# The first of two attention layers computed in column groups beside its gather, and a bitonic sort moved whole to the gather of the second layer

## The chip, the core and the metric

The kernel runs on one core of a Trainium2 chip, in fp32. The metric is device time in microseconds of the whole program, the median of several executions. One further execution was recorded by the hardware profiler, and all rows below come from it. The engines are PE (TensorE: matmuls, with the weight loads, PEld, kept apart), DVE (VectorE), ACT (ScalarE), POOL (GpSimd, which issues the indirect DMAs) and SP (SyncE, which issues most other DMAs).

## The reference

Four graph layers over 100000 nodes of 64 features and 25000 edges, each followed by a residual and a layer norm: a gated layer, two attention (GAT) layers with self loops, a cosine attention, and a message layer. Only the GAT pair matters here. `dst` is sorted, so the edges of one destination are neighbours in the list.

```python
def gat_layer(x, src, dst, W, a_s, a_d, b, concat):
    h = (x @ W).reshape(N, H, C)                 # H = 2 heads of C = 64
    alpha_s = jnp.einsum('nhc,hc->nh', h, a_s)
    alpha_d = jnp.einsum('nhc,hc->nh', h, a_d)
    logits = leaky_relu(alpha_s[src] + alpha_d[dst], 0.2)
    m = segment_max(logits, dst)
    e = exp(logits - m[dst])
    s = segment_sum(e, dst)
    out = segment_sum(h[src] * (e / s[dst])[:, :, None], dst)
    return (out.reshape(N, H * C) if concat else out.mean(axis=1)) + b
src, dst = concat([edge_index[0], loops]), concat([edge_index[1], loops])
h = gat_layer(x, src, dst, W1, ..., concat=True)
out = gat_layer(h, src, dst, W2, ..., concat=False)
```

The cosine layer after it aggregates by `src`, so the kernel sorts the edges by source: that is the sort this text speaks of.

## The kernel before

The 25000 edges stand as 125 partitions by 200 columns; eight columns are a chunk, so a pass over the edges has 25 chunks. The program is a row of blocks with a barrier between them. Within a block each engine has its own hand-written list of instructions, and the lists meet in semaphores; `v.link` lets DVE wait for its own last instruction. Nothing is reordered by a scheduler.

Two blocks matter. **The first GAT layer** (from here on att1) runs from 2097.0 to about 2881 us of the profiled execution, **the second** (att2) from 2881.0 to about 3683.

In att1 POOL issues 200 indirect DMAs (`gather`, L225), one for each column, which fetch the source rows `X1` into `edge_rows`. Beside it DVE runs the first part of a bitonic sort of 32768 pairs over 15 merges (`sort_dve`): an exchange step is seven DVE instructions (L954 to L960), a "turn" is a transpose on PE with two copies on DVE. `CUT` and `PARTS` divide the 120 exchanges, 15 direct steps and 14 turns: merges 1 to 13 run in att1 (91 exchanges), merges 14 and 15 (29 exchanges) in att2. After its part of the sort DVE computes the softmax over segments (`attention_dve`, with `carry_dve` taking values across partitions by two transposes on PE), weighs the rows (`weigh1`, two fifths of it on POOL), sums the rows of each segment with 64 scans of 200 columns for each head (`sum_rows_dve`, L859), and then goes over the 25 chunks: ten products and sums on DVE, eight transposes (L1398), eight matmuls by `heads_w` with three bias matmuls (L1408, L440) on PE, two copies of the turned rows (L1421) and six of the result (L1429, L1430) on ACT; SP loads the nodes' own rows `r_x1` and stores `H2`.

In att2 POOL gathers `H2` in 200 DMAs. DVE does its part of the sort and then begins the attention. SP waits for the end of the sort (`sort_store_sp`, `s_sorted` at 2), stores the pairs, and only then loads `edge_attr` for a projection, which PE and ACT do in pairs of chunks (L1129, L1134; 12 pairs and one chunk). PE comes to the transposes of the attention only after the projection, and DVE waits for them in `carry_dve` (L807 to L809).

Of the kernel before, what the change touches and what calls it, by code (L numbers as in the profile page):

```python
# [35 lines left out]
GROUPS = (0, 10, 18, 22, 24, 25)  # L36
# [78 lines left out]
def build(nc, x, src, dst, edge_attr, gate_w, gate_b, W1, as1, ad1, b1, W2, as2, ad2, b2, beta, Wl, bl, Wn, bn, out):  # L115
    ctx = ExitStack()
    with ctx:
# [38 lines left out]
        x_t = [sb(f"x_t{u}", [D + 1, NC * P]) for u in range(U)]  # L156
# [24 lines left out]
        PLACES = nc.dram_tensor("edge_places", [2, EDGES], I32).ap()  # L181
        EP = nc.dram_tensor("edge_projections", [EDGES, D], F32).ap()
# [548 lines left out]
        key, key_prev, key_next = plane("key"), plane("key_prev"), plane("key_next")  # L731
# [17 lines left out]
        crossings = {"dve": 0, "pe": 0}  # L749
# [31 lines left out]
        def transpose_pe(pe, frm, rows, cols):  # L781
            crossings["pe"] += 1
            pe.wait_ge(s_tin, crossings["pe"])
            pe.transpose(bank[0][0:cols, 0:rows], frm, ident[0:rows, 0:rows]).then_inc(s_tout, 1)  # L784

        def segments_dve(dve):

            dve.tensor_tensor(cont[:, :], key[:, :], key_prev[:, :], ALU.is_equal)
            dve.tensor_tensor(last[:, :], key[:, :], key_next[:, :], ALU.not_equal)
            v.link(dve.tensor_tensor(more[:, :], key[:, :], key_next[:, :], ALU.is_equal))  # L790
# [5 lines left out]
            v.link(dve.tensor_copy(pass_f_t[:, :], bank[0][:, 0:P]))  # L796
            dve.tensor_scalar(pen_f_t[:, :], pass_f_t[:, :], 1.0, -LOW, ALU.subtract, ALU.mult)
            transpose_dve(dve, dve.tensor_copy(cross_in[0:P, :], reach_r[:, 0:1].to_broadcast([P, 128])))
            v.link(dve.tensor_copy(pass_r_t[:, :], bank[0][:, 0:P]))
# [5 lines left out]
        def carry_dve(dve, ends, n, kind, to):  # L805

            transpose_dve(dve, dve.tensor_copy(cross_in[0:P, 0:n], ends))  # L807
            if kind == "hold":
                v.link(dve.memset(crossed[0:n, P:P + 1], 0.0))  # L809
                transpose_dve(dve, dve.tensor_tensor_scan(crossed[0:n, P - 1::-1], pass_r_t[0:n, ::-1], bank[0][0:n, P - 1::-1], 0.0, ALU.mult, ALU.add))  # L810
            else:
                first = LOW if kind == "max" else 0.0
                v.link(dve.memset(crossed[0:n, 0:1], first))
                transpose_dve(dve, dve.tensor_tensor_scan(
                    crossed[0:n, 1:P + 1], (pen_f_t if kind == "max" else pass_f_t)[0:n, :], bank[0][0:n, 0:P], first,
                    ALU.add if kind == "max" else ALU.mult, ALU.max if kind == "max" else ALU.add))
            v.link(dve.tensor_copy(to, bank[0][0:P, 0:n]))
# [78 lines left out]
        CUT = STEPS.index(("direct", SLOT_BITS - 1))  # L896
# [87 lines left out]
        s_idx, s_pre, s_deg, s_sd, s_ninit, s_places, s_placed = sems("s_idx s_pre s_deg s_sd s_ninit s_places s_placed")  # L984
# [9 lines left out]
        def order_dve(dve):  # L994
            dve.tensor_copy(key[:, :], key_i[:, :])
            dve.tensor_copy(key_prev[:, :], prev_i[:, :])
            v.link(dve.tensor_copy(key_next[:, :], next_i[:, :]))
            segments_dve(dve)

        def last_only(dve, to, tmp):  # L1000

            v.link(dve.tensor_scalar(tmp, more[:, :], float(FAR), None, ALU.mult))
            v.link(dve.tensor_tensor(tmp, key[:, :], tmp, ALU.add))
            v.link(dve.tensor_copy(to, tmp))

        with nc.Block() as block:
# [7 lines left out]
            def _(sp):  # L1014
                sp.wait_ge(s_pre, 1)
                load_order(sp, dst, s_idx)
# [6 lines left out]
            def _(dve):  # L1023
# [6 lines left out]
                dve.wait_ge(s_idx, 5 * 16)  # L1030
# [7 lines left out]
                v.link(dve.tensor_copy(heads[1][:, :], norm_place[:, :, 1].bitcast(I32)))  # L1038
                over_segments(dve, "hold", [norm_d[:, :], heads[1][:, :]])
# [158 lines left out]

        s0 = phase("gate", "tanh_in tanh centred squares var dev x1 turned turned_sb terms row", "stored")
# [126 lines left out]
        s1 = phase("att1", "gathered logits exps x turned turned_sb h2 row", "loaded stored")  # L1326
# [6 lines left out]

        def weigh1(eng, chain, at):

            chain.link(eng.tensor_tensor(vb[:, at, :], xa[:, at, 0:D], wide(heads[1][:, at]), ALU.mult))
            return eng.tensor_tensor(xa[:, at, 0:D], xa[:, at, 0:D], wide(heads[0][:, at]), ALU.mult)
# [11 lines left out]

        with nc.Block() as block:  # L1350
            @block.gpsimd
            def _(g):
                g.iota(gray_i[:, :], pattern=[[1, SF]], base=0, channel_multiplier=SF).then_inc(s_sio, 1)  # L1353
                gather(g, rows_of(0, W1ROW, PALL), X1, src_place_i_all, s1.gathered)
                g.wait_ge(s1.gathered, ALL)
                g.wait_ge(s1.exps, 1)
                weigh1(g, pool, GPSIMD_COLS).then_inc(s_shared, 1)

            @block.vector
            def _(dve):  # L1360
                sort_fill_dve(dve)
                sort_start_dve(dve)
                sort_dve(dve, PARTS[0], held[0], held[1])
                attention_dve(dve, s1, xa, D + 1)
                v.link(weigh1(dve, v, VECTOR_COLS))
                dve.wait_ge(s_shared, 1)
                sums = (xa[:, :, 0:D], vb)
                for h in range(H):
                    sum_rows_dve(dve, sums[h], carry_rows[h])

                def body(i, us):
                    for u in us:
                        dve.wait_ge(s1.loaded[u], ROWS_DONE * i + ROWS_DONE)
                        if not is_first(i):
                            dve.wait_ge(s1.turned, 2 * i - 1 + u)
                        for h in range(H):
                            tmp = (n_sq, n_in)[h][u][:, :, :]
                            v.link(dve.tensor_tensor(tmp, r_x1[u][:, :, 0:D], wide(chunk(selfs[h], i, u)), ALU.mult))
                            add_carry(dve, n_out[u][:, :, :], sums[h], carry_rows[h], i, u, n_c[u][:, :, :])
                            v.link(dve.tensor_tensor(tmp, tmp, n_out[u][:, :, :], ALU.add))  # L1380
                            done = dve.tensor_tensor(e_dup[u][:, :, h, :], tmp, wide(chunk(dens[h], i, u)), ALU.mult)
                        done.then_inc(s1.x, 1)
                pairs(nc.vector, ECH, body, v)

            @block.tensor
            def _(pe):
                sort_pe(pe, PARTS[0])
                attention_pe(pe)
                for _ in range(H):
                    carry_pe(pe, D, "sum")  # L1390

                def body(i, us):
                    for u in us:
                        pe.wait_ge(s1.x, turn(i, 1, 0, u, us))
                        if not is_first(i):
                            pe.wait_ge(s1.turned_sb, 2 * i - 1 + u)
                        for c in range(NC):
                            done = pe.transpose(bank[2 * u + c // 4][:, c % 4 * P:(c % 4 + 1) * P], e_dup[u][:, c, :, :].rearrange("p h f -> p (h f)"), ident[0:P, 0:P])  # L1398
                        done.then_inc(s1.turned, 1)
                    for u in us:  # L1400
                        pe.wait_ge(s1.turned_sb, turn(i, 1, 0, u, us))
                        if u or not is_first(i):
                            pe.wait_ge(s1.row, 2 * i + u)
                        for c in range(NC):
                            if c % 3 == 0:
                                cols = min(3, NC - c) * W2ROW
                                add_bias(pe, bank[4 + c // 3][0:P, 0:cols], h2_bias[:, 0:cols])
                            done = pe.matmul(h2_slot(c), turned_pair[u][c // 4][:, c % 4 * P:c % 4 * P + P], heads_w[:, :],  # L1408
                                             start=False, stop=c % 3 == 2 or c == NC - 1)
                        done.then_inc(s1.h2, 1)  # L1410
                pairs(nc.tensor, ECH, body)

            @block.scalar
            def _(act):
                attention_act(act, s1)

                def body(i, us):
                    for u in us:
                        act.wait_ge(s1.turned, turn(i, 1, 0, u, us))
                        for b in range(2):  # L1420
                            done = nc.scalar.copy(turned_pair[u][b], bank[2 * u + b][:, 0:NC // 2 * P])  # L1421
                        done.then_inc(s1.turned_sb, 1)
                    for u in us:
                        act.wait_ge(s1.h2, turn(i, 1, 0, u, us))
                        if not is_first(i):
                            act.wait_ge(s1.stored[u], ROWS_DONE * i)
                        for b, cols in enumerate((3, 3, 2)):
                            at = bank[4 + b][0:P, 0:cols * W2ROW]
                            nc.scalar.copy(own4[:, bass.ds((2 * i + u) * NC + 3 * b, cols), :], at.rearrange("p (c w) -> p c w", w=W2ROW)[:, :, 2 * D:W2ROW])  # L1429
                            done = nc.scalar.copy(flat(r_h2[u][:, 3 * b:3 * b + cols, :]), at)  # L1430
                        done.then_inc(s1.row, 1)
# [327 lines left out]
```

## Time and profile before

| what | value |
|---|---|
| median of 3 runs | 6351.11 us (6345.12 to 6362.34) |
| profiled execution | 6362.28 us, its span 6360.5 us |
| mean granted TensorE clock | 0.523 of full speed |
| busy: PE, PEld | 1449.4 us (23%), 1242.3 us (20%) |
| busy: DVE | 2455.9 us (39%) |
| busy: ACT | 960.8 us (15%) |
| busy: POOL | 2518.6 us (40%) |
| DMA | 394.76 MB, mean 62 GB/s |

The busy shares are means over blocks with different limits: no engine is busy half of the time. What a stage costs is read from stretches of the trace, and from the waits at their ends. The profiled execution is 11.2 us above the median of the runs.

### The profile page before, as it was taken

The numbers are of one execution on the slowest core, as the hardware profiler recorded it, in microseconds if no ns is written. First come the engines' busy times: TensorE is split into PE (matmuls) and PEld (weight loads), VectorE is DVE, ScalarE is ACT, GpSimd is POOL, SyncE is SP. The second block draws the span as 40 slices with busy tenths as digits, with TensorE's granted clock in tenths as the row PEclk, the third lists the DMA queues.
The fourth block names the chain that finished last, engine by engine and source line by source line (L and its number), as shares of the span: only waits on it lengthen the run. The fifth ranks groups of instructions, "written<-read, shape, count | busy, mean of one in ns | idle before, by whom it ended". The sixth has DMA issues, their size and how long they took to land. (4 is left out here: it accounts for less than half of the span.)

```text
span 6360.5 us, 34986 instructions
## 1 busy us (share of the span) xinstructions
PE 1449.4 (23%) x5413; PEld 1242.3 (20%) x5413; DVE 2455.9 (39%) x5060; ACT 960.8 (15%) x2420; POOL 2518.6 (40%) x2417
## 2 busy tenths in 40 slices
PE   1111101787763000271140000000000010043721
PEld 1000100687763000150030000000000010033521
DVE  3010000556668328973118820013485300025454
ACT  0000000454442000020010000012200000022411
POOL 6777777000000650006503067730006777720067
PEclk8555555555555555565555555555555555565655
DMA  2211000454431110022221322224400021133400
GB/s 48 47 44 33 22 17 17 144 156 142 138 119 35 36 22 0 27 87 55 57 74 45 102 65 53 51 72 132 126 0 17 22 44 38 36 85 114 119 22 18
DMA packets 247214, 394.76 MB, mean 62 GB/s; under 512 B 77572, under 2 KB 84982, under 8 KB 247162
## 3 DMA queue, kind: packets, MB, share of 16 engines
q1 hardware_dynamic: 170362, 322.94, 17.0%
q0 software_dynamic: 76800, 71.34, 5.7%
q14 instruction: 46, 0.38, 0.0%
q8 instruction: 6, 0.10, 0.0%
HBM read 185.11 MB, written 211.07 MB: 62 GB/s over the span
## 5 line engine op out<-in xcount | busy, mean ns | idle before, releaser
L570 PE MATMUL banks<-node_w,x_t 65*125 65x200 f32 x1600 | 559.9, 539 | 715.8 <-issue 714.1
L570 PEld LDWEIGHTS banks<-node_w,x_t 65*125 65x125 f32 x1600 | 511.7, 329 | 734.5 <-issue 728.9
L784 PE MATMUL banks<-ident,cross_in 125*2 125x125 f32 (+3 forms) x26 | 10.5, 405 | 2109.5 <-DVE cross_in L807 1477.3
L225 POOL DMA_INDIRECT edge_rows<-x_rows,src_i x400 | 381.6, 954 | 137.2 <-issue 127.7
L238 POOL DMA_INDIRECT out_dram<-n_out,scat_i x200 | 221.4, 1107 | 512.7 <-DVE n_out L1706 450.7
L516 DVE TENSOR_REDUCE n_var<-n_out 125x8 f32<-125x512 f32 x100 | 68.3, 683 | 915.7 <-issue 767.0
L784 PEld LDWEIGHTS banks<-ident,cross_in 125*2 125x2 f32 (+3 forms) x26 | 3.0, 117 | 2114.1 <-DVE cross_in L807 1480.0
L1353 POOL IOTA gray_i<- 128x256 int32 x1 | 0.3, 337 | 977.7 <-POOLq L1200 977.7
L225 POOL DMA_INDIRECT edge_rows<-h_rows,src_i x200 | 192.6, 963 | 396.1 <-POOLq L1350 332.4
L225 POOL DMA_INDIRECT edge_rows<-x_rows,key_i x200 | 196.4, 982 | 358.6 <-DMA norm_s<-sorted_pairs 295.1
L719 DVE TENSOR_REDUCE n_var<-n_sq 125x8 f32<-125x512 f32 x100 | 68.6, 686 | 697.8 <-ACT n_sq L704 628.1
L613 DVE TENSOR_REDUCE n_var<-n_sq 125x8 f32<-125x512 f32 x125 | 85.7, 686 | 612.1 <-ACT n_sq L627 373.6
L238 POOL DMA_INDIRECT x_rows<-r_x,src_scat_i x200 | 220.8, 1104 | 122.0 <-issue 62.4
L225 POOL DMA_INDIRECT edge_rows<-x_rows,dst_place_i x200 | 212.3, 1062 | 68.0 <-issue 68.0
L225 POOL DMA_INDIRECT tops<-norm_rows,src_i x200 | 208.6, 1043 | 73.2 <-issue 71.8
L238 POOL DMA_INDIRECT norm_rows<-edge_rows,scat_i x200 | 208.3, 1042 | 70.8 <-issue 70.8
L225 POOL DMA_INDIRECT edge_rows<-x_rows,norm_s x200 | 202.3, 1011 | 71.5 <-issue 71.5
L225 POOL DMA_INDIRECT edge_rows<-in_x_dram,dst_i x200 | 201.0, 1005 | 71.7 <-issue 71.7
L225 POOL DMA_INDIRECT edge_rows<-in_x_dram,src_i x200 | 192.6, 963 | 70.3 <-issue 63.1
L1348 POOL TENSOR_TENSOR edge_rows<-edge_rows,head 125x5120 f32<-125x5120 f32 x1 | 8.8, 8767 | 506.4 <-ACT head L1641 506.4
L627 ACT ACTIVATE n_sq<-r_x 125x512 f32<-125x512 f32 x125 | 78.6, 629 | 779.8 <-DMA r_x<-x_rows 557.6
L859 DVE TENSOR_TENSOR_SCAN edge_rows<-cont,edge_rows 125x200 f32<-125x200 f32 x384 | 186.2, 570 | 11.1 <-POOL edge_rows L1344 10.9
(331 smaller groups left out, 4965.5 us busy)
## 6 DMA issues: line engine op xcount, KB each, us to landing
h_rows<-r_h SPq DMA_DIRECT2D x125, 462.0 KB
x_rows<-r_x SPq DMA_DIRECT2D x125, 241.5 KB
x_rows<-r_x SPq DMA_DIRECT2D x125, 224.0 KB
r_x<-x_rows SPq DMA_DIRECT2D x125, 224.0 KB
x_rows<-n_out SPq DMA_DIRECT2D x125, 224.0 KB
n_in<-in_x_dram SPq DMA_DIRECT2D x100, 224.0 KB
n_c<-x_rows SPq DMA_DIRECT2D x100, 224.0 KB
out_dram<-n_out SPq DMA_DIRECT2D x100, 224.0 KB
```

The costliest lines, as they stand in the source:

```text
L225: g.indirect_dma_start(out=to[:, j, :] if len(to.shape) == 3 else to[:, j:j + 1], out_offset=None, in_=table, in_offset=bass.IndirectOffse ...
L238: g.indirect_dma_start(out=table, out_offset=bass.IndirectOffsetOnAxis(ap=idx[:, j:j + 1], axis=0), in_=frm[:, j, :] if len(frm.shape) == ...
L516: dve.tensor_reduce(n_var2[u][:, :], n_out[u][:, :, :], AX, ALU.add).then_inc(sn.var2, 1)
L570: done = pe.matmul(product[h][:, n // 2, n % 2, :], x_t[u][:, at:at + P], node_w[:, :], start=True, stop=True)
L613: dve.tensor_reduce(n_var[u][:, :], n_sq[u][:, :, :], AX, ALU.add).then_inc(sx3.var, 1)
L627: nc.scalar.activation(flat(n_sq[u][:, :, :]), flat(r_x2[u][:, :, :]), ACT.Square, scale=D ** -0.5).then_inc(sx3.squares, 1)
L719: dve.tensor_reduce(n_var[u][:, :], n_sq[u][:, :, :], AX, ALU.add).then_inc(so.var, 1)
L784: pe.transpose(bank[0][0:cols, 0:rows], frm, ident[0:rows, 0:rows]).then_inc(s_tout, 1)
L859: done = dve.tensor_tensor_scan(rows[:, :, f], cont[:, :], rows[:, :, f], 0.0, ALU.mult, ALU.add)
L1348: return eng.tensor_tensor(xc[:, at, :], xc[:, at, :], wide(heads[0][:, at]), ALU.mult)
L1353: g.iota(gray_i[:, :], pattern=[[1, SF]], base=0, channel_multiplier=SF).then_inc(s_sio, 1)
```

## The change

`CUT` becomes 0: att1 keeps only the start of the sort (the load of the pairs and two copies to `held`), and all 15 merges run in att2 beside the gather of `H2`.

Att1 is computed in four groups of columns, of 10, 8, 4 and 3 chunks (80, 64, 32 and 24 columns); `GROUPS` loses a boundary for that. The gather signals each group by a semaphore of its own (`s_got`). For a group DVE computes logits, a running maximum, the exponents' arguments (exp on ACT), the masses, the two weighings and 128 scans of running sums that start from the column before the group (`running_softmax`), then merges the node's own term (`merge_own`). For each chunk of the group ACT scales the node's own row for both heads (`own_chunk`, 16 activations), DVE makes two products and two sums, and PE and ACT turn and multiply as before. Each chunk's mixed rows `e_dup` are also stored to a new table `ED`. POOL weighs nothing in att1 any more. Segments that cross a partition are mended at the end: `ends_in` carries maxima and sums across partitions, POOL gathers the one row per partition from `ED`, it is mixed anew, run through PE, and scattered over `H2`.

Smaller: the order of the edges is compared in integers (three copies fewer in each of three blocks), the setup computes the columns of the first segment ends (nine small DVE instructions), some semaphores are shared by blocks, and the last group of the cosine block is 3 chunks in place of 2 and 1.

```diff
-GROUPS = (0, 10, 18, 22, 24, 25)
+GROUPS = (0, 10, 18, 22, 25)
...
-        CUT = STEPS.index(("direct", SLOT_BITS - 1))
+        CUT = 0
         PARTS = ((0, CUT), (CUT, len(STEPS)))
...
+        def running_softmax(dve, s, rows, at, n, sums, weigh):
...
+            for h in range(H):
+                done = dve.scalar_tensor_tensor(scales[:, h, c], scales[:, h, c], 0.0, pen_f[:, c], ALU.min, ALU.add)
+            done.then_inc(s.args, 1)
+            dve.wait_ge(s.exps, 2 * n + 1)
+            for h in range(H):
+                done = dve.tensor_tensor_scan(masses[:, h, c], scales[:, h, c], scales[:, 2 + h, c], masses[:, h, a - 1:a] if a else 0.0, ALU.mult, ALU.add)
+            v.link(weigh(dve, c))
+            for h in range(H):
+                for f in range(D):
+                    done = dve.tensor_tensor_scan(sums[h][:, c, f], scales[:, h, c], sums[h][:, c, f], sums[h][:, a - 1, f:f + 1] if a else 0.0, ALU.mult, ALU.add)
+            v.link(done)
...
             @block.gpsimd
             def _(g):
                 g.iota(gray_i[:, :], pattern=[[1, SF]], base=0, channel_multiplier=SF).then_inc(s_sio, 1)
-                gather(g, rows_of(0, W1ROW, PALL), X1, src_place_i_all, s1.gathered)
-                g.wait_ge(s1.gathered, ALL)
-                g.wait_ge(s1.exps, 1)
-                weigh1(g, pool, GPSIMD_COLS).then_inc(s_shared, 1)
+                for n, (start, end) in enumerate(groups):
+                    gather(g, rows_of(0, W1ROW, PALL), X1, src_place_i_all, s_got[n], range(start * NC, end * NC))
...
             @block.vector
             def _(dve):
                 sort_fill_dve(dve)
+                own_logits(dve)
                 sort_start_dve(dve)
                 sort_dve(dve, PARTS[0], held[0], held[1])
-                attention_dve(dve, s1, xa, D + 1)
-                v.link(weigh1(dve, v, VECTOR_COLS))
-                dve.wait_ge(s_shared, 1)
                 sums = (xa[:, :, 0:D], vb)
...
+                for n, (start, end) in enumerate(groups):
+                    dve.wait_ge(s_got[n], got_done(n, 1))
+                    running_softmax(dve, s1, xa, D + 1, n, sums, weigh)
+                    merge_own(dve, s1, n, 1.0)
+                    for i in range(start, end):
+                        u, c, w = i % 2, slice(i * NC, i * NC + NC), slice((i - start) * NC, (i - start) * NC + NC)
+                        parts = (n_sq[u], n_in[u])
+                        for h in range(H):
+                            done = dve.tensor_tensor(parts[h][:, :, :], sums[h][:, c, :], wide(mixes[:, h, w]), ALU.mult)
+                        v.link(done)
+                        dve.wait_ge(s1.own, i + 1)
+                        for h in range(H):
+                            done = dve.tensor_tensor(e_dup[u][:, :, h, :], e_dup[u][:, :, h, :], parts[h][:, :, :], ALU.add)
+                        done.then_inc(s1.x, 1)
+                ends_in(dve, s1, sums)
...
+                for start, end in groups:
+                    for i in range(start, end):
+                        turn_chunk(i)
+                        if i > start:
+                            heads_chunk(i - 1)
+                    heads_chunk(end - 1)
+                ends_pe(pe)
...
+                def own_chunk(i, start):
+                    u = i % 2
+                    act.wait_ge(s1.loaded[u], ROWS_DONE * (i // 2 + 1))
+                    if i >= 2:
+                        act.wait_ge(s1.turned, i - 1)
+                        act.wait_ge(s1.mixed[u], ROWS_DONE * (i // 2))
+                    for c in range(NC):
+                        w = (i - start) * NC + c
+                        for h in range(H):
+                            done = nc.scalar.activation(e_dup[u][:, c, h, :], r_x1[u][:, c, 0:D], ACT.Copy, scale=mixes[:, 2 + h, w:w + 1])
+                    done.then_inc(s1.own, 1)
...
+                    for i in range(start, end):
+                        own_chunk(i, start)
+                        if i > start:
+                            turned_chunk(i - 1)
+                            row_chunk(i - 1)
```

How the lists stand, at three places. First DVE in att1, from the last two rows of the first sort part on. Before, with `den`, `self` and `own` the logits' parts:

```order
L966 COPY att<-n_t 128x256 [waits s_v]
L967 COPY att<-o_t 128x256
L1284 COPY den<-own 125x200
L1285 TENSOR_TENSOR self<-own 125x200
```

Of the change at the same place (with `x_t` the tile that holds scales, mixes, peaks and masses):

```order
L969 COPY att<-n_t 128x256 [waits s_v]
L970 COPY att<-o_t 128x256
L1398 TENSOR_TENSOR x_t<-edge_rows,den 125x80 [waits s_got0]
L1398 TENSOR_TENSOR x_t<-edge_rows,den 125x80
L1401 SCALAR_TENSOR_TENSOR x_t<-x_t 125x80 [waits s_v]
...
L1415 SCALAR_TENSOR_TENSOR x_t<-x_t 125x80 [waits s_att1_exps]
L1415 SCALAR_TENSOR_TENSOR x_t<-x_t 125x80
L1538 TENSOR_TENSOR edge_rows<-edge_rows,x_t 125x5120
L1539 TENSOR_TENSOR edge_rows<-edge_rows,x_t 125x80x64 [waits s_v]
L1419 SCALAR_TENSOR_TENSOR edge_rows<-x_t,edge_rows 125x80 [waits s_v]
L1419 SCALAR_TENSOR_TENSOR edge_rows<-x_t,edge_rows 125x80 x127
```

The two copies stood behind 13 merges and stand behind none; in their place DVE waits for the first 80 columns and works on them (the listing calls the 128 scans SCALAR_TENSOR_TENSOR).

Second, DVE at the start of att2, after the resume of the pairs from `att1`, `att2` (`att`). Before:

```order
L928 COPY o_t<-att 128x256
L929 COPY n_t<-att 128x256
L941 TENSOR_SCALAR bits_i<-gray_i 128x256 [waits s_v]
L942 TENSOR_SCALAR att_tmp<-bits_i 128x256 [waits s_v]
L943 TENSOR_TENSOR n_t<-n_t,att_tmp 128x256 [waits s_v]
L947 COPY n_t<-banks 128x256 [waits s_stout]
```

Of the change:

```order
L931 COPY o_t<-att 128x256
L932 COPY n_t<-att 128x256
L942 TENSOR_SCALAR bits_i<-bits_i 128x256 [waits s_v]
L945 TENSOR_SCALAR att_tmp<-bits_i 128x256 [waits s_v]
L946 TENSOR_TENSOR n_t<-n_t,att_tmp 128x256 [waits s_v]
L957 TENSOR_TENSOR att_tmp<-n_t 128x128 [waits s_v]
```

The block began with the direct step of merge 14 and now begins with that of merge 1; the attention of att2 stands behind all 15.

Third, ACT's chunk loop in att1, one pair of chunks. Before (`own`, `r_h` are the two parts of the result):

```order
L1421 COPY n_t<-banks 128x500 [waits s_att1_turned]
L1421 COPY n_t<-banks 128x500
L1421 COPY o_t<-banks 128x500 [waits s_att1_turned]
L1421 COPY o_t<-banks 128x500
L1429 COPY own<-banks 125x12 [waits s_att1_h2]
L1430 COPY r_h<-banks 125x396
```

Of the change, from the third chunk of the first group on:

```order
L1624 ACTIVATE e_dup<-r_x,x_t 125x64 [waits s_att1_mixed0,s_att1_turned,s_att1_loaded0]
L1624 ACTIVATE e_dup<-r_x,x_t 125x64 x15
L1630 COPY o_t<-banks 128x500 [waits s_att1_turned]
L1630 COPY o_t<-banks 128x500
L1640 COPY own<-banks 125x12 [waits s_att1_h2]
L1641 COPY r_h<-banks 125x396
...
L1624 ACTIVATE e_dup<-r_x,x_t 125x64 [waits s_att1_mixed1,s_att1_turned,s_att1_loaded1]
```

Two chunks were turned before the results of either were copied; now the 16 scalings of chunk i+1 stand behind the results of chunk i-1, and DVE's sums for chunk i+1 wait for them.

## Rows read from the trace of the kernel before

**Rows 1.** Busy time by stretch (x: instructions), granted clock, DMA share and rate.

```profile
core 0: us, PE busy (x) PEld busy (x) DVE busy (x) ACT busy (x) POOL busy (x), PEclk, DMA share, GB/s
2097.00:2125.00 28.00, 0.00 (x0) 0.00 (x0) 14.48 (x55) 1.28 (x1) 21.15 (x23) 0.50 0.24 54
2125.00:2372.00 247.00, 0.00 (x0) 0.00 (x0) 47.38 (x188) 0.00 (x0) 171.22 (x179) 0.50 0.16 26
2372.00:2509.00 137.00, 11.15 (x40) 7.15 (x40) 114.58 (x460) 0.00 (x0) 0.00 (x0) 0.50 0.00 0
2509.00:2639.00 130.00, 4.57 (x12) 2.25 (x12) 121.22 (x212) 1.15 (x4) 17.72 (x2) 0.50 0.00 0
2639.00:2867.00 228.00, 159.45 (x649) 120.66 (x648) 169.43 (x251) 56.45 (x187) 0.00 (x0) 0.60 0.27 81
3089.00:3304.00 215.00, 92.94 (x326) 66.41 (x326) 4.79 (x15) 28.63 (x50) 37.32 (x39) 0.50 0.26 72
```

**Rows 2.** POOL's list: first and last of the 200 gathers of att1.

```profile
2097.79 0.95 POOL L225 DMA_INDIRECT edge_rows<-x_rows,src_i  x1 [0.36 <-issue]
...
2352.45 1.05 POOL L225 DMA_INDIRECT edge_rows<-x_rows,src_i  x1 [0.30 <-issue]
```

**Rows 3.** DVE's list: exchange steps beside the gather, and after it.

```profile
2172.98 0.29 DVE L954 TENSOR_TENSOR att_tmp<-n_t 128x128 f32<-128x128 f32 x1 [4.66 <-remote]
...
2182.78 0.31 DVE L954 TENSOR_TENSOR att_tmp<-n_t 128x128 f32<-128x128 f32 x1 [4.70 <-remote]
...
2371.07 0.29 DVE L954 TENSOR_TENSOR att_tmp<-n_t 128x128 f32<-128x128 f32 x1 [4.70 <-remote]
...
2380.42 0.29 DVE L954 TENSOR_TENSOR att_tmp<-n_t 128x128 f32<-128x128 f32 x1
```

**Rows 4.** DVE's list: first step, merge 13 and end of each part of the sort.

```profile
2110.70 0.29 DVE L924 CAST o_t<-att 128x256 f32<-128x256 int32 x1 [12.36 <-DMA att<-edge_places]
...
2480.94 0.29 DVE L941 TENSOR_SCALAR bits_i<-gray_i 128x256 int32<-128x256 int32 x1
...
2509.20 0.29 DVE L966 COPY att<-n_t 128x256 f32<-128x256 f32 x1
...
3089.16 0.33 DVE L966 CAST att<-n_t 128x256 int32<-128x256 f32 x1 [4.70 <-issue]
```

**Rows 5.** Att2: two pairs of the projection on PE, and DVE's wait.

```profile
3249.23 1.09 PE L1129 MATMUL banks<-ident,n_in 125*128 125x125 f32 x4 [5.05 <-DMA n_in<-in_edge_attr_dram]
...
3261.91 1.09 PE L1129 MATMUL banks<-ident,n_in 125*128 125x125 f32 x4 [5.01 <-DMA n_in<-in_edge_attr_dram]
...
3304.03 0.06 DVE L809 MEMSET crossed<- 2x1 f32 x1 [194.39 <-PE banks L784]
```

**Rows 6.** DVE's list in att1: one weighing of 120 columns, 64 scans in a row.

```profile
2557.38 8.16 DVE L1336 TENSOR_TENSOR edge_rows<-edge_rows,head 125x7680 f32<-125x7680 f32 x1
...
2605.76 31.59 DVE L859 TENSOR_TENSOR_SCAN edge_rows<-cont,edge_rows 125x200 f32<-125x200 f32 x64
```

**Rows 7.** Groups by shape: scans of 200 and of 125 elements (busy, mean ns).

```profile
L859 DVE TENSOR_TENSOR_SCAN edge_rows<-cont,edge_rows 125x200 f32<-125x200 f32 x384 | 186.2, 570 | 11.1 <-POOL edge_rows L1344 10.9
L814 DVE TENSOR_TENSOR_SCAN crossed<-pass_f_t,banks 64x125 f32<-64x125 f32 x6 | 2.4, 405 | 0.2
```

**Rows 8.** The eight matmuls of two chunks of att1 (19 PE instructions): stretches.

```profile
2676.30:2682.20 5.90, 5.70 (x19) 4.16 (x19) 5.35 (x8) 0.02 (x1) 0.00 (x0) 0.52 0.28 90
2708.70:2712.30 3.60, 3.32 (x19) 2.38 (x19) 0.00 (x0) 0.98 (x4) 0.00 (x0) 1.00 0.84 236
```

**Rows 9.** One chunk of att1 on PE and ACT: result copies, transposes, copies behind.

```profile
2682.18 0.17 ACT L1429 COPY own<-banks 125x12 f32 x1 [5.98 <-PE banks L1408]
...
2683.25 1.93 PE L1398 MATMUL banks<-ident,e_dup 125*128 125x125 f32 x8 [1.20 <-DVE e_dup L1381]
...
2685.21 1.05 ACT L1421 COPY n_t<-banks 128x500 f32<-128x500 f32 x2 [1.65 <-PE banks L1398]
```

More of the change, by code:

```diff
@@ L1196, in project_act, with got_done @@
             pairs(nc.scalar, ECH, body)
+        groups = list(zip(GROUPS, GROUPS[1:]))
+        s_got = [sem(f"s_got{n}") for n in range(len(groups))]
+        def got_done(n, passes):
+            return 16 * NC * (groups[n][1] - groups[n][0]) * passes
         s0 = phase("gate", "tanh_in tanh centred squares var dev x1 turned turned_sb terms row", "stored")
@@ L1324, in attention_pe @@
             over_segments_pe(pe, "sum", 2)
-        s1 = phase("att1", "gathered logits exps x turned turned_sb h2 row", "loaded stored")
+        s1 = phase("att1", "args exps own x turned turned_sb h2 row", "loaded mixed stored")
+        s_first = sem("s_first")
         xa, vb = rows_of(0, W1ROW), rows_of(J * W1ROW, D)
@@ new lines, in ends_act, with ends_pe @@
+        def ends_act(act, s):
+            act.wait_ge(s.args, 3 * len(groups) + 1)
+            nc.scalar.activation(end_exp, end_exp, ACT.Exp)
+            nc.scalar.activation(first_exp, first_exp, ACT.Exp).then_inc(s.exps, 1)
+        def ends_pe(pe):
+            carry_pe(pe, H, "max")
+            for _ in range(H):
+                transpose_pe(pe, cross_in[0:P, 0:D + 1], P, D + 1)
+                transpose_pe(pe, cross_in[0:P, 0:D + 1], P, D + 1)
+                transpose_pe(pe, crossed[0:D + 1, 0:P], D + 1, P)
@@ L1350, in build @@
+        crossings["bank"] = bank[7]
+        first_mixed, first_row = e_dup[1][:, 0, :, :], r_h2[1][:, 0, :]
         with nc.Block() as block:
@@ L1385, in _ @@
             @block.tensor
             def _(pe):
+                over_segments_pe(pe, "hold", 2)
                 sort_pe(pe, PARTS[0])
[L1388 to L1410, printed above, removed]
@@ L1413, in _ @@
+                pe.wait_ge(s1.turned_sb, ECH + 1)
+                pe.wait_ge(s1.row, ECH)
+                add_bias(pe, bank[4][0:P, 0:W2ROW], h2_bias[:, 0:W2ROW])
+                pe.matmul(bank[4][0:P, 0:W2ROW], turned_pair[0][0][:, 0:P], heads_w[:, :], start=False, stop=True).then_inc(s1.h2, 1)
             @block.scalar
             def _(act):
[L1415 to L1431, printed above, removed]
@@ L1549, in _ @@
                     sp.wait_ge(s2.stored[u], ROWS_DONE * ((ECH + 1 - u) // 2))
[L1552 to L1554 removed]
+        s3 = phase("cos", "norms roots logits exps centred squares var dev x3", "scattered")
         xr, xc = rows_of(0, D), rows_of(J * D, D)
```

316 lines of the change are left out of this document (240 added, 76 removed).

## The prediction, made before the changed kernel was run

> **What bounds the kernel now.** I read the table by stretch first. Att1 is a chain of stages, each bound by another engine [rows 1]. While POOL gathers, DVE starts 188 instructions in 247 us and is busy in 47 of them; as soon as the gather is over it starts 460 in 137 us and is busy in 115. Then come attention and sums (130 us, DVE) and the chunk loop (228 us, PE and DVE, granted clock 0.60). Att1 lasts 784 us, from 2097 to 2881.
>
> DVE's list shows what the slow stretch is. An exchange step is seven DVE instructions. Beside the gather the next step starts 9.80 us after the one before (2172.98 to 2182.78), with an idle time of 4.7 us ahead of it, while one instruction still lasts 0.29 us [rows 3]. 9.80 over seven is 1.40 us for each instruction: they run at their own length, but the wait that follows a run of them is met only when 1.4 us for each has passed. Behind the gather there is no such idle time (2380.42), and 460 instructions in 137 us are 0.30 us each [rows 1, 3]. I call this a slot. The first 28 us are free of slots (55 instructions), and slots end about 20 us behind the last gather, which is issued at 2352.45: the last full wait is at 2371.07 [rows 1 to 3]. Counted from a block's start, slots hold from 28 to about 277 us. What makes a slot the trace doesn't tell.
>
> The sort's first part ends at 2509.20, 412 us into att1 [rows 4]. In att2 the second part ends at 3089.16, still in slots (the idle time ahead is 4.70), and DVE is let out of its wait on PE only at 3304.03, 423 us after the block's start, for PE does the projection first: 194 us of waiting [rows 4, 5].
>
> **Att2: the whole sort.** Its work grows by 13 merges and shrinks by the 13.7 us that DVE waits in att1 for the pairs (2110.70 less 2097.0). The rates are att1's: 28 us free, slots to about 275 (39 gathers are still to be issued at 3089 [rows 1], which at 1.28 us ends them at 3139, 258 us into the block), then free. So merges 1 to 13 take 412 less 13.7, that is 398 us. Merge 13 took 28.3 us (2480.94 to 2509.20) [rows 4]; each later one has one exchange more, seven instructions at 0.30, say 2 us, so merges 14 and 15 take 30 and 32. The sort ends 460 us into the block.
>
> Behind it the projection waits for the sort's store, and it no longer lies beside the gather. A pair of chunks takes 12.68 us unhindered (3249.23 to 3261.91) [rows 5]; 12 pairs are 152, and the store, first load and last chunk are some 9 (an estimate: one wait for an input of 5 us [rows 5] and a chunk). DVE goes on at 460 + 161 = 621 us where it did at 423: **+198 us**. Before, this sort part and the first pairs were hidden by the gather, which lasts 255 us [rows 2]; now 185 us of sort stand behind it, uncovered. Bounds: 185 (store and load hidden) to 212 (two more inputs waited for).
>
> **Att1: what goes.** Without the sort DVE needs nothing until group 0 has landed. 80 gathers at 254.66/199 = 1.28 us are 102 us [rows 2]. Then 12 small instructions, an exp and two masses go by slots: some 16 at 1.4 and two hand-overs, to about 130. Two weighings and 128 scans follow. By their own length the scans are short, but 128 slots are 179 us, so the wait behind them would be met at 315 and is met when slots end, at **277**. Bounds: 260 (chunks begin before) and 315 (the slots owed are served out).
>
> That makes group 0 done at about 284 with the merge (18 small instructions and an exp), with all ten of its chunks still to come. Chunks could hardly run before anyway: a chunk is 16 activations on ACT and 27 matmul instructions on PE, and by slots each is over 22 and 38 us.
>
> **Groups 1 to 3**, 120 columns. A scan takes 0.494 us of 200 columns (31.59/64) [rows 6]; 570 against 405 ns for 200 and 125 elements is 2.2 ns a column [rows 7], which leaves 0.05. The groups' scans of 64, 32 and 24 columns then take 0.20, 0.12 and 0.11: 128 of each make 55 us. The trace shows no scan that starts from a column; the bounds are nothing and a scan's fixed part, 570 less 200 x 2.2 = 0.13 us, for 384 scans nothing to 50 us; I take 0.06, or 22. Weighing: 8.16 us for 120 columns [rows 6], twice, 16. Small instructions: 32 for each group at 0.30 with links [rows 1], 29, and six exps of about 1.2 with the hand-overs, 7. Until ACT comes to a group's exp it copies the results of the chunk before: some 6 a group, 18. Together **147**.
>
> **The chunk loop** becomes a ring. ACT's 16 activations for chunk i+1 stand behind the result copies of chunk i-1, which stand behind PE's matmuls of i-1, which stand behind the transposes of i, which need DVE's sums for i, which need the activations for i. One round: activations 16 x 0.2 = 3.2 (between 0.17 for 12 elements and 0.53 for 500 [rows 9]), sums 1.3 (two of 512 elements at 8.16/7680 us each [rows 6], with a start of 0.1), transposes 1.9, matmuls 5.7 at the lower level of the clock (0.52 of full speed) or 3.3 at the higher (1.00), result copies 1.4 (2682.18 to 2683.56, that is 2685.21 less 1.65) [rows 8, 9]. With hand-overs 14.2 at 1.2 GHz and 11.2 at 2.4 GHz; the loop before had a mean of 0.60 [rows 1], and a ring leaves PE idle more often, so I take 13.5. Full rounds are two fewer than chunks in each group, 8 + 6 + 2 + 1 = 17: **230 us**, and four group starts of some 8 (two sets of activations, sums): **32**.
>
> SP moves 276 KB in, 528 KB out and now 512 KB to `ED` for each chunk, 1.3 MB in 13.5 us, 97 GB/s, where the loop before moved 81 at a DMA share of 0.27 [rows 1]. I take this as hidden; at 81 GB/s it would make 16 us a chunk. The activations of a chunk wait for the `ED` store of two chunks before, and behind them in ACT's list stand the copies for which PE waits: if that store is late, the whole ring is.
>
> **The end**: last chunk's matmuls and copies 9, carries across partitions with some 50 DVE instructions 10, POOL's gather and scatter of one row each and the mending 17: **36**.
>
> Att1: 277 + 7 + 147 + 230 + 32 + 36 = **729** against 784, **-55 us**. What was 135 us of uncovered sort is gone, but the groups and the ring take 80 more than attention, sums and loop did. Setup: nine small instructions, less copies, +1.5. Cosine: its last group lies before the end of work that DVE is still at, nothing.
>
> Sum: -55 + 198 + 1.5 = +145. The profiled execution of 6362.3 becomes 6507; it stood 11.2 above the median, so **6496**.
>
> **Rivals.**
> 1. Faster: no slots on the new order. If group 0's scans and the sort went beside the gathers at their own length, group 0 would be ready at 161 (102, small instructions and exp 10, weighings 11, scans 128 x 0.23, merge 7), its chunks done at 277, and att1 last some 606 (-178); the 703 instructions of merges 1 to 13 at 0.30 are 211 us and with 62 more the sort would be done at 273, DVE at 434 (+11). Net -166: 6187. It decides once att1's gain passes the sort's cost, and with the sort still in slots (+198) no gain worked out here does, so both stretches must be free. For it: the first 28 us are free. Against: durations beside the gather are those behind it, 0.29 us, and it is the wait after seven instructions that has grown to 4.7 [rows 3]. 4 in 100. The Trainium skill ("SBUF — State Buffer", section Who interferes with whom) has a rule on this side: only the port pair that DVE and GpSimd share contends, as a lock, and DMA contends with no engine; by it an instruction might last longer beside the gather, but PE, ACT and a wait on a semaphore would lose nothing, and the result would be near this rival's. The rows show the reverse: the instructions are not longer, and the waits are.
> 2. The clock stays at the higher level in the ring: round 11.2, -39, and about -15 in transposes and group ends: 6440. For it: stretches at 1.00 in the loop before [rows 8]. Against: that loop's mean is 0.60 with PE busy 70% [rows 1], and the ring has it busy less. 18 in 100.
> 3. The ring is longer: ED's store bounds it (16 us, +43) or the owed slots of the scans are served out (+38): 6535 to 6580. 17 in 100.
> 4. Nothing measurable, since att1 gains what att2 loses: 277 to 784 would have to shrink by 200, more than ring and groups hold at the higher clock. 4 in 100.
>
> My forecast, 6450 to 6545, has 57 in 100. The range reaches to the rivals 2 and 3: 6400 to 6580. A run is told from no change at 0.3%, 19 us. Faster 0.05 (rival 1 and a rest), same 0.04, slower 0.91.
>
> **What would show it.** Right: group 0's scans begin about 130 us into att1 and the first own-row activation not before 270; rounds of 13 to 14 us between first activations of chunks; the sort's end 460 us into att2 and the wait in `carry_dve` let out at about 620; no idle time of 4.7 us behind the gather. Wrong: chunks stored beneath the gather; a sort done at 300; a projection that starts before it.

## The result, and the profile after

The changed kernel takes 6480.6 us (median of 8) against 6357.0 for the kernel before (8 runs): ratio 1.0203, interval 1.0185 to 1.0221, slower by 124 us. The forecast was 6496. In the profiled executions att1 went from 784.1 to 707.8 us (-76; forecast -55), and DVE was let out of its wait in att2 620.9 us into the block in place of 423.0 (+198; forecast +198). The profiled execution of the change took 6480.2 us, where the sum gave 6507 before its correction to the median: 27 below, 21 of it in att1.

The table of busy time by stretch after the change; its first three rows answer to [rows 1] from 2097 to 2372, the fourth and fifth to the chunk loop (the fifth with the softmax of groups 1 to 3), the sixth is the end of att1, the last three are att2:

```profile
core 0: us, PE busy (x) PEld busy (x) DVE busy (x) ACT busy (x) POOL busy (x), PEclk, DMA share, GB/s
2098.00:2200.00 102.00, 0.73 (x2) 0.36 (x2) 7.97 (x27) 0.97 (x1) 77.24 (x82) 0.50 0.19 35
2200.00:2249.00 49.00, 0.00 (x0) 0.00 (x0) 47.01 (x163) 1.43 (x4) 45.95 (x11) 0.50 0.04 7
2249.00:2409.00 160.00, 25.35 (x89) 18.77 (x89) 11.30 (x19) 26.37 (x105) 105.52 (x110) 0.50 0.23 52
2409.00:2480.00 71.00, 37.17 (x135) 27.57 (x135) 13.08 (x22) 30.96 (x122) 0.00 (x0) 0.52 0.30 95
2480.00:2768.00 288.00, 113.27 (x405) 83.86 (x405) 147.21 (x547) 93.62 (x366) 0.00 (x0) 0.51 0.22 69
2768.00:2805.60 37.60, 16.92 (x58) 11.26 (x58) 14.14 (x58) 4.56 (x18) 2.45 (x2) 0.55 0.15 44
2805.60:3083.00 277.40, 1.12 (x4) 0.72 (x4) 73.34 (x290) 0.00 (x0) 193.06 (x200) 0.50 0.22 49
3083.00:3265.60 182.60, 14.49 (x52) 9.30 (x52) 155.79 (x628) 0.00 (x0) 0.00 (x0) 0.50 0.00 0
3265.60:3426.50 160.90, 92.93 (x326) 66.38 (x326) 4.48 (x16) 28.73 (x50) 0.00 (x0) 0.50 0.27 80
```

Att2 is as foreseen: 290 DVE instructions beside the gather, 628 in the 183 us behind it, then 161 us in which PE does the projection and DVE does 16 instructions. Att1 holds a surprise in its second row. From 2200 to 2249 DVE runs 163 instructions and is busy in 47 of 49 us, beside the gather, while POOL starts only 11 gathers and the DMAs move 7 GB/s. DVE's list there (columns as in [rows 3]):

```profile
2200.50 0.50 DVE L1398 TENSOR_TENSOR x_t<-edge_rows,den 125x80 f32<-125x80 f32 x2 [88.60 <-DMA edge_rows<-x_rows,src_i]
...
2209.78 5.49 DVE L1539 TENSOR_TENSOR edge_rows<-edge_rows,x_t 125x5120 f32<-125x5120 f32 x1
2215.30 28.43 DVE L1419 TENSOR_TENSOR_SCAN edge_rows<-x_t,edge_rows 125x80 f32<-125x80 f32 x128
2243.77 0.39 DVE L1428 TENSOR_TENSOR x_t<-x_t,self 125x80 f32<-125x80 f32 x2
...
2281.68 0.69 DVE L1553 TENSOR_TENSOR e_dup<-e_dup,n_sq 125x512 f32<-125x512 f32 x1 [22.77 <-remote]
...
2357.28 0.69 DVE L1553 TENSOR_TENSOR e_dup<-e_dup,n_sq 125x512 f32<-125x512 f32 x1 [73.06 <-remote]
...
2408.69 0.69 DVE L1553 TENSOR_TENSOR e_dup<-e_dup,n_sq 125x512 f32<-125x512 f32 x1 [48.87 <-ACT e_dup L1624]
...
2423.10 0.69 DVE L1553 TENSOR_TENSOR e_dup<-e_dup,n_sq 125x512 f32<-125x512 f32 x1 [11.91 <-ACT e_dup L1624]
...
2437.51 0.69 DVE L1553 TENSOR_TENSOR e_dup<-e_dup,n_sq 125x512 f32<-125x512 f32 x1 [11.91 <-ACT e_dup L1624]
```

The 128 scans take 28.43 us, 0.22 each, and the next instruction, which waits for them, starts at once: no slot in them. Group 0's scans were done 146 us into att1, not 277. POOL's list of gathers in that time:

```profile
2203.20 0.95 POOL L227 DMA_INDIRECT edge_rows<-x_rows,src_i  x1 [0.30 <-issue]
2204.45 6.12 POOL L227 DMA_INDIRECT edge_rows<-x_rows,src_i  x1 [0.30 <-issue]
2210.88 5.22 POOL L227 DMA_INDIRECT edge_rows<-x_rows,src_i  x1 [0.30 <-issue]
2216.40 28.16 POOL L227 DMA_INDIRECT edge_rows<-x_rows,src_i  x1 [0.30 <-issue]
2244.87 0.95 POOL L227 DMA_INDIRECT edge_rows<-x_rows,src_i  x1 [0.30 <-issue]
...
2386.80 0.95 POOL L227 DMA_INDIRECT edge_rows<-x_rows,src_i  x1 [0.30 <-issue]
```

A gather that POOL issues in 0.95 us takes 6.12, 5.22 and 28.16 us, as long as DVE's two weighings and its scans: each stands until DVE is through. The last gather starts at 2386.80, 288 us behind the first and not 255 [rows 2].

Behind that, slots are back. Counting chunks from 0, the sums of chunks 2, 3 and 4 wait 23, 73 and 49 us. The last matmul of the results of chunk 1 on PE:

```profile
2290.49 1.24 PE L1594 MATMUL banks<-heads_w,o_t 128*125 128x132 f32 x4
```

The copy on ACT that waits for it, and two later copies:

```profile
2342.52 0.17 ACT L1640 COPY own<-banks 125x12 f32<-125x12 f32 x1 [66.65 <-issue]
...
2349.49 0.58 ACT L1630 COPY n_t<-banks 128x500 f32<-128x500 f32 x1 [1.05 <-issue]
2350.88 0.58 ACT L1630 COPY n_t<-banks 128x500 f32<-128x500 f32 x1 [0.82 <-issue]
```

PE is done at 2291.7, and ACT goes on 51 us later. That fits slots on PE: it had done 62 matmuls since 2253.9, and 62 of 1.40 us would end at 2341 (an estimate; the rows don't show where the 51 us arise). ACT's two later copies stand 1.39 us apart, a slot of its own. The results of chunks 0 and 1 were stored beneath the gather, at 2270.4 and 2343.9 by SP's list. Five chunks are out of DVE by 2409; from there a round is 14.4 us (2423.10 to 2437.51) at a granted clock of 0.50 to 0.52. The end of the sort and of DVE's wait in att2, which answer to the last rows of [rows 4, 5]:

```profile
3265.34 0.29 DVE L969 CAST att<-n_t 128x256 int32<-128x256 f32 x1
...
3426.47 0.06 DVE L812 MEMSET crossed<- 2x1 f32 x1 [156.18 <-PE banks L787]
```

### The profile page after: what moved, and what is told of

Same layout as the page of the kernel before. It is cut to its first block and busy times, and to the rows that moved or that the text cites. A ratio compares the mean times of both kernels' runs of the same rounds, so it can differ in the third digit from the quotient of the medians.

```text
span 6478.4 us, 35110 instructions
## 1 busy us (share of the span) xinstructions
PE 1466.2 (23%) x5415; PEld 1251.8 (19%) x5415; DVE 2403.2 (37%) x5423; ACT 1056.6 (16%) x2828; POOL 2546.4 (39%) x2417
## 5 line engine op out<-in xcount | busy, mean ns | idle before, releaser
L227 POOL DMA_INDIRECT edge_rows<-x_rows,src_i x400 | 418.4, 1046 | 134.8 <-issue 134.8
L1137 ACT ACTIVATE n_sq<-n_c 125x512 f32<-125x512 f32 x100 | 62.9, 629 | 795.2 <-DVE n_c L1122 795.2
```

Source lines behind the costliest of these rows:

```text
L227: g.indirect_dma_start(out=to[:, j, :] if len(to.shape) == 3 else to[:, j:j + 1], out_offset=None, in_=table, in_offset=bass.IndirectOffse ...
L1137: nc.scalar.activation(flat(n_sq[u][:, :, :]), flat(n_c[u][:, :, :]) if frm is None else frm(u), ACT.Square, scale=D ** -0.5).then_inc(s.s ...
```

## The experiments

Ratios are to the kernel before, run on the same chip beside each.

**The two parts apart.** e1_groups_only is the change with the old division of the sort, e2_sort_only the kernel before with only the sort moved:

```diff
-        CUT = 0
+        CUT = STEPS.index(("direct", SLOT_BITS - 1))
```

```diff
-        CUT = STEPS.index(("direct", SLOT_BITS - 1))
+        CUT = 0
```

> The changed kernel with the sort divided as before (merges 1 to 13 ahead of group 0 in att1, 14 and 15 in att2). Theory 1, the time is a sum of two parts, of which the groups by themselves cost: the sort part ends 412 us into att1, all columns have landed, group 0's softmax and merge take 48 us, its chunks 123 (8 and eight rounds of 14.4), groups 1 to 3 and the end 325 as in the changed kernel: att1 about 915 us against 784 before, att2 as before (DVE let out 423 us into it): 6357 + 131 = 6488 us, no faster than the change. Theory 2, the groups themselves gain the 76 us that att1 became shorter and only the sort costs: below 6300 us.

> The kernel before with only the whole sort moved to att2. Theory 1: att2 lets DVE out 621 us into it (+198), att1 waits for the gather (some 262 us) in place of the sort's end (412) and then takes 372 us as before and some 10 in slots: about 645 us, -139. Sum 6357 + 59 = 6416 us, faster than the whole change by 65. Theory 2, the groups gain: 6357 + 198 less at most 76, about 6480 to 6555.

e1: 1.0197 (1.0180 to 1.0214), +126 us; att1 907.7 us, att2's wait out at 426. e2: 1.0067 (1.0048 to 1.0086), +43; att1 630.7, att2's wait out at 625. So theory 1 holds for both: the groups by themselves cost as much as the whole change, and the move of the sort alone costs a third of it. The two add up to 169, the change has 124; the 45 between them would be what the groups gain by lying beside the gather; each ratio is known to about 12 us. In e2 the attention behind the gather was back in slots for some ten waits, and still att1 lost 153 us.

**The overlap taken away.** e9_groups_behind_gather waits for all four groups' gathers first:

```diff
-                for n, (start, end) in enumerate(groups):
+                for n in range(len(groups)):
                     dve.wait_ge(s_got[n], got_done(n, 1))
+                for n, (start, end) in enumerate(groups):
                     running_softmax(dve, s1, xa, D + 1, n, sums, weigh)
```

> The changed kernel with DVE waiting for all four groups' gathers before group 0, so that nothing of att1 lies beside the gather. Theory 1, the overlap earns what group 0's softmax and its first chunks do early: group 0 starts some 262 us into att1, its softmax and merge take 48, its ten chunks 121, the rest 325: att1 756 us against 708, +48, ratio to before about 1.028. Theory 2, the overlap earns nothing, since the gather is held up by 31 us and the chunks beside it crawl: ratio 1.020 as in the change.

1.0266 (1.0243 to 1.0288), 40 us more than the change's 1.0203; att1 759.0 us (756 expected), +51 in the profiles. That is what the overlap is worth, and it agrees with the 45 above. Theory 2 falls.

**Why the scans had no slots.** e4_reduces_for_scans puts an instruction with one input in the place of group 0's scans, whose sums are thus left out:

```diff
+                    if n == 0:
+                        done = dve.tensor_reduce(heads[h][:, f:f + 1], dens[h][:, 0:b - a], AX, ALU.add)
+                    else:
                         done = dve.tensor_tensor_scan(sums[h][:, c, f], scales[:, h, c], ...
```

> The changed kernel with group 0's 128 scans replaced by 128 reduces of 80 columns of one plane, so group 0's sums are left out. Theory A, the scans were free of slots since DVE's run of two-input instructions kept POOL from issuing (28.5 us without a gather) and slots go with the issuing: with reduces the gather has no such pause (only the two of 5.5 us at the weighings, some 267 us in all) and the wait behind the reduces is met only when slots end, about 270 us into att1 and not at 146. Theory B, an engine that has idled (88 us) has so many instructions free: the wait behind the reduces is met within 50 us of group 0's start, near 150, and the gather still ends at 267.

DVE's list, with the reduces and the instruction behind them:

```profile
2223.86 2.52 DVE L1420 TENSOR_REDUCE head<-den 125x1 f32<-125x80 f32 x17
...
2228.48 0.24 DVE L1420 TENSOR_REDUCE head<-den 125x1 f32<-125x80 f32 x1 [1.19 <-issue]
2229.88 0.24 DVE L1420 TENSOR_REDUCE head<-den 125x1 f32<-125x80 f32 x1 [1.17 <-issue]
...
2385.31 0.39 DVE L1431 TENSOR_TENSOR x_t<-x_t,self 125x80 f32<-125x80 f32 x2 [5.38 <-remote]
```

POOL's list at the same time:

```profile
2224.95 0.95 POOL L227 DMA_INDIRECT edge_rows<-x_rows,src_i  x1 [0.30 <-issue]
2226.21 0.95 POOL L227 DMA_INDIRECT edge_rows<-x_rows,src_i  x1 [0.30 <-issue]
```

Theory A holds: POOL goes on at 1.26 us a gather, 17 reduces run in a row, and the later ones start 1.40 us apart, to 279 us into att1. Theory B falls: DVE had idled 88 us, as in the change, and ran 33 instructions freely. Here a slot is seen bare: an instruction that waits for nothing starts only every 1.40 us. The single execution took 6536 us where the kernel before takes 6377 on the same chip, a ratio of 1.025 and some 30 us more than the change; att1 is 730.1 us against 707.8.

So a run of DVE instructions with two inputs in SBUF holds POOL up, reduces don't, and under the held gather the scans met no slots. That the halt keeps the slots away is argued and not shown: no run halts POOL in another way, and e9 below meets slots after the last gather. The Trainium skill ("SBUF — State Buffer", Who interferes with whom) has the halt: DVE with two SBUF inputs contends with a GpSimd instruction that reads SBUF, and a reduce never contends. These rows agree (28.16 us against 0.95, for gathers whose offsets `src_i` lie in SBUF), though one gather stood under 128 instructions in a row. The same section reports that tensor_tensor was not seen to stall a DMA that GpSimd issues; here it did, for 6.12 and 5.22 us under the two weighings, and the measurement decides.

**The round of the chunk loop.** e3_own_ahead moves ACT's activations one step up:

```diff
+                    own_chunk(start, start)
                     for i in range(start, end):
-                        own_chunk(i, start)
                         if i > start:
                             turned_chunk(i - 1)
+                        if i + 1 < end:
+                            own_chunk(i + 1, start)
+                        if i > start:
                             row_chunk(i - 1)
```

> The changed kernel with ACT's own-row activations of chunk i+1 placed ahead of the result copies of chunk i-1. Theory 1, the round of 14.4 us is the ring through ACT: it falls to what PE needs, 1.9 transposes, 5.9 matmuls, 1.4 result copies, about 9.5; 14 full rounds behind the gather, -70 us: 6410 us. Theory 2, the round is set by the transfers (1.3 MB a chunk): it stays at 14 and the time at 6480 us.

1.0152 (1.0135 to 1.0169), some 32 us less than the change; the round fell to between 11.5 and 12.2, not to 9.5. The activations now wait for their input, in ACT's list:

```profile
2574.60 3.93 ACT L1624 ACTIVATE e_dup<-r_x,x_t 125x64 f32<-125x64 f32 x16 [5.49 <-DMA r_x<-x_rows]
2586.12 3.93 ACT L1624 ACTIVATE e_dup<-r_x,x_t 125x64 f32<-125x64 f32 x16 [5.44 <-DMA r_x<-x_rows]
```

Both theories held in part: the ring bound the round, and the wait for the load stood 2 to 3 us behind it. e5_row_on_chip keeps e3's order and takes the 512 KB a chunk away; DVE picks each partition's first segment end out of the chunk, and SP loads as soon as the activations are done:

```diff
+                        for h in range(H):
+                            to = parts[h] if i else picked[h]
+                            done = dve.tensor_tensor(to[:, :, :], e_dup[u][:, :, h, :], wide(first_end[:, c]), ALU.mult)
...
-                    sp.wait_ge(s1.x, i + 1)
-                    rows_dma(sp, edge_rows(ED, i // 2, u, 2 * D), flat(e_dup[u][:, :, :, :].rearrange("p c h f -> p c (h f)")), s1.mixed[u])
                     if i + U < ECH:
+                        sp.wait_ge(s1.own, i + 1)
                         load(i + U)
```

> The changed kernel with the activations ahead (as in the run before) and without the store of the mixed rows to ED: DVE picks each partition's first segment end on the chip with two products and two sums a chunk, behind the sums that PE waits for. Theory 1, with the activations ahead the round of 11.6 us was the transfers (1.3 MB a chunk): without the 512 KB it falls to PE's own 1.9 + 5.9 + 1.4 and a hand-over, about 9.6; 14 rounds behind the gather, -67 us against the change: ratio to before about 1.009. Theory 2, the transfers don't set it (their DMA share is only 0.34) and the round stays at 11.6: ratio 1.015 as before this edit.

1.0096 (1.0075 to 1.0117), att1 650.9 us: theory 1. The edit both drops bytes and lets SP load earlier, and the DMA share over some rounds of e3 is only 0.34, so which of the two shortened the round isn't shown. PE's list shows it, 9.93 us:

```profile
2557.01 1.93 PE L1590 MATMUL banks<-ident,e_dup 125*128 125x125 f32 x8 [2.19 <-DVE e_dup L1548]
2566.94 1.93 PE L1590 MATMUL banks<-ident,e_dup 125*128 125x125 f32 x8 [2.17 <-DVE e_dup L1548]
```

**Sort steps where DVE is idle.** e6_sort_in_ring is e5 with merges 1 to 8 taken back into att1 (with buffers that the chunk loop doesn't use):

```diff
+                sort = sort_by_steps(dve, PARTS[0], held[0], held[1])
+                for _ in range(16):
+                    next(sort)
...
+                        if i >= 4:
+                            next(sort, None), next(sort, None)
```

> The last kernel with merges 1 to 8 of the sort taken back into att1: 16 of their 44 steps in DVE's wait for group 0, the rest two a chunk where DVE waits for PE and ACT in the chunk loop. Theory 1, DVE's idle time there is free, and in att2 the work left for after the gather is what counts: some 640 instructions, 271 of them beside the gather, 369 x 0.30 behind it, so the sort ends 386 us into att2 and not 460, -74 us: ratio about 0.998. Theory 2, the steps stretch the chunk rounds by 2 us each: ratio 1.003 or more.

0.9982 (0.9968 to 0.9997), 10 runs: as expected, and within 0.3% of the kernel before. The sort ends 387.8 us into att2 (386 expected), the rounds are 9.9 to 11.

**The projection.** DVE still waited 157 us for PE in att2. e7_projection_beside_body is e6 with the projection beside att2's loop over chunks, a pair of chunks in turn with a pair; e8_before_projection does the same to the kernel before. PE's part of the edit (ACT's and SP's lists change to match):

```diff
                 sort_pe(pe, PARTS[1])
-                project_pe(pe)
                 attention_pe(pe)
                 over_segments_pe(pe, "hold", 2)
                 carry_pe(pe, D, "sum")
+                project_pe(pe)
```

> The last kernel with the projection of the edge attributes moved from behind the sort to beside att2's loop over chunks, where PE has nothing to do. Theory 1, DVE's wait of 156 us in the carry goes, and the loop is stretched by some 20 (two copies more on ACT and 512 KB more for each chunk pair): -135 us: ratio about 0.977. Theory 2, the loop is bound by ACT and the transfers too, and grows by what the wait gave, 10 us a pair: ratio 0.998 as before this edit.

> The kernel before with the same move of the projection alone. Theory 1, its wait in the carry (194 us, of which the first part lies beside the end of the sort's work) goes and the loop grows by some 20: -170 us, ratio about 0.973, so the change gains nothing from the place of the projection that the kernel before could not have had. Theory 2, as above: ratio 1.0.

e7: 0.9740 (0.9713 to 0.9768), 6212 us; e8: 0.9756 (0.9735 to 0.9776), 6223 us. The wait is gone in both; in e7 DVE comes to the carry 5 us behind the end of the sort:

```profile
3156.90 0.29 DVE L973 CAST att<-n_out 128x256 int32<-128x256 f32 x1
...
3162.35 0.06 DVE L811 MEMSET crossed<- 2x1 f32 x1 [0.48 <-PE banks L786]
```

So the projection's place was worth more than all else here (155 us), and neither kernel needed the change for it; with it, the mended groups are level with the old stages.

**A stock of instructions.** In e7 group 0's scans had fallen into slots. Its list, with the wait ahead of group 0 and the scans:

```profile
2208.22 0.49 DVE L1404 TENSOR_TENSOR x_t<-edge_rows,den 125x80 f32<-125x80 f32 x2 [11.94 <-DMA edge_rows<-x_rows,src_i]
...
2229.76 3.71 DVE L1425 TENSOR_TENSOR_SCAN edge_rows<-x_t,edge_rows 125x80 f32<-125x80 f32 x16
...
2273.89 0.33 DVE L1425 TENSOR_TENSOR_SCAN edge_rows<-x_t,edge_rows 125x80 f32<-125x80 f32 x1 [1.07 <-issue]
```

e10_fewer_steps_ahead is e7 with 8 sort steps ahead of group 0:

```diff
-                for _ in range(16):
+                for _ in range(8):
```

> The kernel with the projection beside the loop, with 8 sort steps ahead of group 0 in place of 16. There DVE's list had only 12 us of idle time before group 0, its scans ran out after 16 and came 1.4 us apart, and group 0 was ready 281 us into att1; with 19 us of it, in the kernel before that, they ran in 28.5 us and it was ready at 152. Theory 1, in slots an engine has a stock of instructions that an idle time fills: with 8 steps, all within the first 28 us, DVE idles over 60 us, the 128 scans run in one go with POOL halted for some 28 us, group 0 is ready near 150 and the time falls by some 10 us (ratio about 0.972). Theory 2, it is chance from one execution to the next: no relation to the steps ahead, and the scans may be spread again.

```profile
2206.25 0.49 DVE L1404 TENSOR_TENSOR x_t<-edge_rows,den 125x80 f32<-125x80 f32 x2 [76.83 <-DMA edge_rows<-x_rows,src_i]
...
2221.05 28.44 DVE L1425 TENSOR_TENSOR_SCAN edge_rows<-x_t,edge_rows 125x80 f32<-125x80 f32 x128
```

The scans run in one go, as theory 1 has it, and group 0 is ready at 151. The time is 0.9746 (0.9729 to 0.9762), no different from e7: of the 130 us that group 0 is earlier, the chunks in slots give back all but 8 (att1 655.0 against 663.4). One execution of each was profiled, so chance isn't excluded, but of the six kernels that scan group 0 beside the gather, the five whose DVE had idled 19 us or more had the scans in one go or nearly (the change, e3, e5, e6, e10), and e7 with 12 us had not. Idle time isn't all of it: e4 after 88 us ran 33 instructions freely, and e9 after 240 us, its gathers all issued, ran 34, of which 18 were scans, before slots held it for another 8 us:

```profile
2371.86 4.00 DVE L1419 TENSOR_TENSOR_SCAN edge_rows<-x_t,edge_rows 125x80 f32<-125x80 f32 x18
...
2377.45 0.33 DVE L1419 TENSOR_TENSOR_SCAN edge_rows<-x_t,edge_rows 125x80 f32<-125x80 f32 x1 [1.07 <-issue]
...
2383.75 16.48 DVE L1419 TENSOR_TENSOR_SCAN edge_rows<-x_t,edge_rows 125x80 f32<-125x80 f32 x74 [0.37 <-issue]
```

So a stock alone does not carry 128 scans; they went through only where a gather stood under them, and what lets it stand in one execution and not in another stays open.

## Why the prediction was right, and where it was not

The whole sort in att2: right to a microsecond. End of the sort 459.8 us into the block (460 forecast), DVE out at 620.9 (621). e2, with the sort moved alone, repeats it (625), and e6 shows that the same sum holds for fewer merges.

Groups 1 to 3, group starts, rounds behind group 0 and the end: 325 us (2480.3 to 2805.6) against 147 + 122 + 24 + 36 = 329. In detail the round was longer, 14.4 us for 13.5, since the clock stayed at the lower level through the ring, for which the prediction's own sum was 14.2; the softmax of the three groups was shorter, 134 for 147. The scans' price, an estimate with unknown start values, was 77 and came to 31.4 + 23.7 + 21.9 = 77.

The step that failed is group 0: "128 slots are 179 us, so the wait behind them would be met at 315 and is met when slots end, at 277". It was met at 146: the scans kept POOL from issuing and met no slots. The forecast of where its activations start, "not before 270", was wrong by 120 us, and the sign of being wrong that the prediction named, chunks stored beneath the gather, came for two chunks. That the time came out near all the same has a reason that the text gave in the next sentence: "Chunks could hardly run before anyway". By 2409 five of the ten chunks were out of DVE, two of them free and three in slots, and the tenth was done 383 us into att1 where the forecast had it at 284 + 8 + 8 x 13.5 = 400. That is 17 of the 21 us by which att1 was missed (-76 for -55); the other 4 are the 325 for 329.

What the step was worth, e4 shows: there slots did hold group 0, to 279 us, and att1 is 730.1 us where the forecast had 729. The rest of the sum stood; the scans without slots made att1 22 us shorter.

Rival 1 (no slots) fell, though half of its condition came: group 0 was ready at 151 us (161 there), but the sort in att2 and the chunks in att1 were in slots, and the tenth chunk was done at 383 and not 277. Rival 2 fell with the clock at 0.50 to 0.52 in the loop. Rival 3's wait for transfers lay hidden in the change, under a ring 2 to 3 us longer (e3), and its slots owed by the scans did not come. Rival 4 fell with the 124 us.

## What to carry to other kernels

Work moved beside a gather is not hidden by being there: count instructions, not their lengths, and look at what a run of them does to the gather itself. When a stage is moved ahead of a wait, add up what stands between it and the next engine that waits for it; here 161 us of projection stood behind the sort, and moving that was worth more than three times what moving the sort lost (155 us in e8, 43 in e2). A pipeline by chunks is as slow as the loop of its waits: one engine's list, in which the next chunk's first step stood behind the last chunk's last, cost 2 to 3 us a round and hid a wait for a load just under it.

## What the runs showed of the hardware that was not expected

An indirect DMA's issue on POOL, 0.95 us, stood up to 28.2 us under DVE instructions with two inputs in SBUF, and not under reduces (e4). Beside a gather an instruction starts every 1.40 us on DVE (e4) and, for two copies of the change, on ACT; PE's results reached ACT 51 us late after 62 matmuls and their loads. Some instructions run freely first: 55 at the start of a block [rows 1], 33 after an idle time of 88 us (e4), 34 after 240 (e9); the 163 in 49 us of the change ran while gathers stood. After the last gather slots went on for some 20 to 30 us (in e9 from 2354.5 to 2383.8). What a slot is stays open: all that is shown is that it comes with POOL's issuing, ends some time after it, and goes by the count of DVE's instructions and not by their length.
